# Gathering neighbour rows in the order of neighbour counts, with maxima and index lists scattered through DRAM

## The diff under test

The nodes of a graph are ranked by falling number of neighbours (up to 25). VectorE makes two 0/1 tables from the selected keys (`classes`), TensorE sums them into each node's position (`rank`), and VectorE picks it out (`place`). GpSimd scatters each node's list of 25 indices and its own number to that position in DRAM, and SyncE loads the sorted lists. Tile t then gathers `SLOTS[t]` slots for nodes of similar count, 122 per graph. Only if a tile's first node has more neighbours than slots, the rest is fetched and merged one at a time. The maxima are scattered by node number to DRAM and loaded again for the first layer. GpSimd scatters the last maxima of a graph before the lists of the next. Selection runs one graph further ahead. `kinds` has one buffer instead of two, and the adjacency is loaded a second time for it.

The diff, cut to its core:

```diff
-GSLOTS = 3
-ALWAYS = 13
-PAIRS = (SAMPLES - ALWAYS) // 2
+
+
+SLOTS = (25, 25, 18, 14, 12, 11, 9, 8)
+
+FIRST = (0, 25, 50, 0, 25, 50, 14, 37)
+FREED = (-1, 0, -2, 1, 2, 3, 1, 2)
+GROWS = 68
+KINDS = SAMPLES + 1
...
-        blank = nc.dram_tensor("blank", [P, 2 * PAIRS * C], F32, kind="Internal").ap()
+        lists = nc.dram_tensor("lists", [N, KINDS], U32, kind="Internal").ap()
+        agg_rows = nc.dram_tensor("agg_rows", [N, C], F32, kind="Internal").ap()
...
+        gath = sb("gath", [P, GROWS * C], F32)
+        spare = sb("spare", [P, C], F32)
+        larger = sb("larger", [P, C], F32)
...
+            def load_kinds(g, t, first=False):
+
+                if not first:
+                    sp.wait_ge(kinds_sb, 8 * g + (t - 2 if t >= 3 else (-1, 0, -2)[t]))
                     sp.sem_inc(sp_turn, 1)
-                sp.dma_start(raw[:, t % 2, :], adj_v[g, t]).then_inc(adj_in[t % 2], 16)
+                sp.dma_start(kraw[:, t % 3, :], adj_v[g, t]).then_inc(kraw_in[t % 3], 16)
+
+            def load_lists(g, q):
+                sp.wait_ge(listed, 16 * T * (g + 1))
+                sp.sem_inc(sp_turn, 1)
+                sp.dma_start(order[q][:, :, :], lists.rearrange("(t p) s -> p t s", p=P)).then_inc(lists_in, 16)
+
+            def load_agg(g, first=False):
+                if not first:
+
+                    sp.wait_ge(hnT_ps, 6 * g)
+                    sp.sem_inc(sp_turn, 1)
+                    sp.wait_ge(rest_ready, 8 * g - 6)
+                    sp.sem_inc(sp_turn, 1)
+                sp.wait_ge(agg_scattered, 16 * T * (g + 1))
+                sp.sem_inc(sp_turn, 1)
+                sp.dma_start(hn[:, :, :], agg_rows.rearrange("(t p) c -> p t c", p=P)).then_inc(agg_in, 16)
...
+            def iteration(g, q, left=3):
+                o = 1 - q
+                if left >= 1:
+                    for t in range(3):
+                        load_kinds(g + 1, t)
+                if left >= 2:
+                    load_adj(g + 2, 5)
+                    load_adj(g + 2, 6)
                     sp.wait_ge(h0T_ps, g + 1)
                     sp.sem_inc(sp_turn, 1)
                     load_x0(g + 2, q)
-                if ahead >= 1:
-                    for t in range(5, T):
-                        load_adj(g + 1, t)
-                if ahead >= 2:
-                    load_adj(g + 2, 0)
+                    load_adj(g + 2, 7)
+                if left >= 3:
+                    for t in range(3):
+                        load_adj(g + 3, t)
+                if left >= 1:
+                    for t in range(3, 6):
+                        load_kinds(g + 1, t)
+                if left >= 2:
                     sp.wait_ge(reduced, 8 * g + 8)
                     sp.sem_inc(sp_turn, 1)
                     store_h0(g + 2, q)
-                    load_adj(g + 2, 1)
-                    load_adj(g + 2, 2)
-                    load_adj(g + 2, 3)
-                    load_adj(g + 2, 4)
+                if left >= 3:
+                    load_adj(g + 3, 3)
+                    load_adj(g + 3, 4)
+                if left >= 1:
+                    for t in range(6, T):
+                        load_kinds(g + 1, t)
+                    load_agg(g + 1)
+                if left >= 2:
+                    load_lists(g + 2, q)
...
+            def gather_slot(q, t, s, dst):
+                return nc.gpsimd.indirect_dma_start(
+                    out=dst, out_offset=None, in_=h0_rows[q][:, :],
+                    in_offset=bass.IndirectOffsetOnAxis(ap=order[q][:, t, s:s + 1], axis=0))
+
+            def scatter_lists(g, q):
+
+                pool.wait_ge(position_ready, g + 1)
+                pool.sem_inc(pool_turn, 1)
+                for t in range(T):
+                    nc.gpsimd.indirect_dma_start(
+                        out=lists[:, :], out_offset=bass.IndirectOffsetOnAxis(ap=position[q][:, t:t + 1], axis=0),
+                        in_=idx[q][:, t, :], in_offset=None,
+                    ).then_inc(listed, 16)
+
+            def scatter_best(g, q, t):
+
+                pool.wait_ge(reduced, 8 * g + t + 1)
+                pool.sem_inc(pool_turn, 1)
                 nc.gpsimd.indirect_dma_start(
-                    out=gath[:, t % GSLOTS, s * C:(s + 1) * C], out_offset=None, in_=h0_rows[q][:, :],
-                    in_offset=bass.IndirectOffsetOnAxis(ap=idx[:, t, s:s + 1], axis=0),
-                ).then_inc(gathered[t % GSLOTS], 16)
-
-            def gather(g, q, first=False):
+                    out=agg_rows[:, :], out_offset=bass.IndirectOffsetOnAxis(ap=order[q][:, t, SAMPLES:KINDS], axis=0),
+                    in_=best[:, t, :], in_offset=None,
+                ).then_inc(agg_scattered, 16)
+
+            def gather_tile(g, q, t, first):
+
+                slots = SLOTS[t]
+                if t < 6 and not (first and t < 3):
+                    pool.wait_ge(reduced, 8 * g + FREED[t])
+                pool.sem_inc(pool_turn, 1)
+                for s in range(slots):
+                    row = FIRST[t] + s
+                    gather_slot(q, t, s, gath[:, row * C:(row + 1) * C]).then_inc(gathered[t], 16)
+                if slots == SAMPLES:
+                    return
+
+                beyond = pool.value_load(order[q][0:1, t, slots:slots + 1], min_val=0, max_val=N)
+                with pool.If(beyond < N):
+                    head = gath[:, FIRST[t] * C:(FIRST[t] + 1) * C]
+                    pool.wait_ge(gathered[t], 16 * slots * (g + 1))
+                    pool.sem_inc(pool_turn, 1)
+                    steps = {"n": 0}
+
+                    def link(ins):
+                        steps["n"] += 1
+                        ins.then_inc(spare_used, 1)
+                        pool.wait_ge(spare_used, steps["n"])
+                        pool.sem_inc(pool_turn, 1)
+
+                    for s in range(slots, SAMPLES):
+                        gather_slot(q, t, s, spare[:, :]).then_inc(spare_in, 16)
+                        pool.reg_add(spare_count, spare_count, 16)
+                        pool.wait_ge(spare_in, spare_count)
+                        pool.sem_inc(pool_turn, 1)
+
+                        link(nc.gpsimd.tensor_tensor(larger[:, :], head, spare[:, :], ALU.subtract))
+                        link(nc.gpsimd.tensor_scalar(larger[:, :], larger[:, :], 0.0, None, ALU.is_gt))
+                        link(nc.gpsimd.tensor_tensor(head, head, larger[:, :], ALU.mult))
+                        link(nc.gpsimd.tensor_scalar(larger[:, :], larger[:, :], -1.0, 1.0, ALU.mult, ALU.add))
+                        link(nc.gpsimd.tensor_tensor(spare[:, :], spare[:, :], larger[:, :], ALU.mult))
+                        link(nc.gpsimd.tensor_tensor(head, head, spare[:, :], ALU.add))
+                    pool.sem_clear(spare_used)
+                pool.sem_inc(rest_done, 1)
+
+            def gather(g, q, first=False, last=False):
 
                 pool.wait_ge(h0_stored, 16 * g + 16)
...
+                pool.sem_inc(pool_turn, 1)
+                pool.wait_ge(lists_in, 16 * g + 16)
+                for t in range(T):
+                    gather_tile(g, q, t, first)
+                    if 3 <= t < T - 1:
+                        scatter_best(g, q, t - 3)
+                for t in range(4, T):
+                    scatter_best(g, q, t)
+                if not last:
+                    scatter_lists(g + 1, 1 - q)
+
+            scatter_lists(0, 0)
             gather(0, 0, first=True)
             with pool.Fori(0, (B - 2) // 2) as pair:
                 gather(pair * 2 + 1, 1)
                 gather(pair * 2 + 2, 0)
-            gather(B - 1, 1)
+            gather(B - 1, 1, last=True)
...
-            def copy_kinds(g, q, t):
-                act.wait_ge(adj_in[t % 2], 16 * (4 * g + t // 2 + 1))
-                nc.scalar.copy(kinds[q][:, t, :], raw[:, t % 2, :]).then_inc(kinds_sb, 1)
+            def copy_kinds(g, t):
+                act.wait_ge(kraw_in[t % 3], 16 * ((3, 3, 2)[t % 3] * g + t // 3 + 1))
+                nc.scalar.copy(kinds[:, t, :], kraw[:, t % 3, :]).then_inc(kinds_sb, 1)
...
                 nc.scalar.copy(ideg, psC[:, :]).then_inc(ideg_sb, 1)
-                if ahead >= 2:
+                if left >= 2:
                     normalise0(g + 2, q)
+                if left >= 1:
                     act.wait_ge(mask_ready, 3 * g + 3)
-                    copy_kinds(g + 2, q, 0)
+                    for t in range(3):
+                        copy_kinds(g + 1, t)
                 elu(g, 1)
                 split(g, 1)
-                if ahead >= 2:
-                    copy_kinds(g + 2, q, 1)
-                    copy_kinds(g + 2, q, 2)
+                if left >= 1:
+                    for t in range(3, 6):
+                        copy_kinds(g + 1, t)
                 elu(g, 2)
-
-            copy_kinds(0, 0, 0)
+                if left >= 1:
+                    for t in range(6, T):
+                        copy_kinds(g + 1, t)
...
+            def classes(g):
+
```

(228 more changed lines are left out.)

120 lines of the change are left out of this document (45 added, 75 removed).

## The program it belongs to

```python
# per graph, 8 graphs: x 1024 x 128 f32, adj 1024 x 1024 int32 (0 or 1), nodes with low numbers have more neighbours
def _L0_gnn_ref(A, X, W, b):                      # N = 1024, S = 25
    mask = A != 0
    scores = jnp.where(mask, -jnp.arange(N), -inf)
    vals, idx = jax.lax.top_k(scores, S)          # the first 25 neighbours of each node
    valid = vals > -inf
    feats = jnp.where(valid[..., None], jax.vmap(lambda x, i: x[i])(X, idx), -inf)
    agg = feats.max(axis=2)
    degree = mask.sum(axis=-1)
    agg = jnp.where((degree <= S)[..., None], jnp.maximum(agg, 0.0), agg)
    return relu(concat([X, agg]) @ W + b)
...
h = relu(layernorm(x)); x = x + _L0_gnn_ref(adj, h, ...)   # maximum over neighbours
h = relu(layernorm(x)); x = x + _L1_gnn_ref(h, adj, ...)   # attention, softmax over axis 1, elu
h = relu(layernorm(x)); x = x + _L2_gnn_ref(h, adj, ...)   # attention, softmax over the last axis
h = relu(layernorm(x)); x = x + _L3_gnn_ref(h, ..., adj, adj)  # two relational convolutions, elu
```

## Baseline

| | us |
|---|---|
| median of 3 runs | 2077.16 |
| lowest, highest | 2073.48, 2078.78 |
| the profiled execution's own time | 2074.24 |
| its span in the profile | 2072.4 |
| VectorE busy | 1622.5 (78%) |
| GpSimd busy | 1455.8 (70%) |
| TensorE busy | 983.7 (47%) |
| ScalarE busy | 676.0 (33%) |
| mean granted TensorE clock | 0.778 |

### One profiled run, no edit

One profiled execution on the slowest core, in us unless ns is written; L12 is line 12 of the kernel. 1 busy time (PEld: TensorE's weight loads), 2 busy tenths in 40 slices (PEclk: granted clock), 3 DMA queues, 4 the chain that ended last, 5 costly groups with the idle time before them and its releaser, 6 DMA issues.

```text
span 2072.4 us, 18268 instructions
## 1 busy us (share of the span) xinstructions
PE 983.7 (47%) x5254; PEld 648.4 (31%) x5254; DVE 1622.5 (78%) x2542; ACT 676.0 (33%) x1118; POOL 1455.8 (70%) x1437
## 2 busy tenths in 40 slices
PE   0000053546535554364545465274555555375576
PEld 0000031433325232352325232252425232353363
DVE  8636797879969689888978789898888799774563
ACT  2001043333324333342433334242433343241443
POOL 5777777777778777777778777777777777774000
PEclk9999987777767768686777778687677787586888
DMA  4355533464253633444343643434333533334000
GB/s 146 83 62 97 110 82 49 61 94 122 72 60 47 108 111 71 58 88 98 103 58 53 96 125 71 60 78 114 104 57 52 98 114 71 49 56 60 0 1 11
DMA packets 92723, 157.96 MB, mean 76 GB/s; under 512 B 25334, under 2 KB 59132, under 8 KB 92604
## 3 DMA queue, kind: packets, MB, share of 16 engines
q0 software_dynamic: 47936, 104.95, 32.1%
q1 hardware_dynamic: 44668, 51.66, 7.6%
HBM read 147.33 MB, written 9.18 MB: 76 GB/s over the span
## 4 chain that ended last, share of the span: by engine, by line
POOL 55%; issue 23%; DVE 11%; PE 6%; DMA 3%; ACT 2%; POOLq 1%; DVEq 0%; ACTq 0%
POOL gath L322 54%; DMA gath<-blank 3%; DVE top L606 3%; DVE key L608 2%; PE psA L908 1%; DVE agg L631 1%; PE psB L986 1%; PE psA L950 1%; DVE score L660 1%; DVE key L595 1%; DVE hcT L716 1%; PE psB L877 0%; POOL gath L351 0%; ACT score L454 0%; DVE stats L569 0%
## 5 line engine op out<-in xcount | busy, mean ns | idle before, releaser
L322 POOL DMA_INDIRECT gath<-h_rows,idx x1392 | 1433.1, 1030 | 440.1 <-issue 422.9
L631 DVE TENSOR_REDUCE agg<-gath 128x128 f32<-128x3200 f32 x64 | 356.4, 5574 | 262.9 <-DMA gath<-h_rows,idx 137.7
L606 DVE MAX8 top<-key 128x8 f16<-128x1024 f16 x256 | 307.9, 1219 | 6.1 <-DVE key L595 2.0
L383 ACT ACTIVATE prob<-score,negmax 128x1024 f32<-128x1024 f32 x128 | 147.0, 1149 | 346.8 <-DVE negmax L660 223.6
L608 DVE MATCH_REPLACE8 key<-top,key 128x1024 f16<-128x1024 f16 x192 | 231.3, 1207 | 0.0
L986 PE MATMUL psB<-prob,gz 128*128 128x512 f32 x256 | 140.1, 680 | 164.9 <-ACT gz L393 164.9
L877 PE MATMUL psB<-ident,hn 128*128 128x128 f32 x192 | 52.2, 428 | 270.2 <-ACT hn L422 253.0
L908 PE MATMUL psA<-mask,score 128*128 128x512 bf16 x768 | 169.4, 379 | 1.6 <-ACT score L454 1.6
L422 ACT ACTIVATE hn<-xs,shift,root 128x128 f32<-128x128 f32 x168 | 66.9, 480 | 235.1 <-DVE shift L582 235.1
L950 PE MATMUL psA<-gn,probT 128*128 128x128 f32 x1024 | 135.0, 290 | 0.0
L950 PEld LDWEIGHTS psA<-gn,probT 128*128 128x128 f32 x1024 | 129.4, 206 | 0.8
(11 more groups left out here) (126 smaller groups left out, 1758.5 us busy)
## 6 DMA issues: line engine op xcount, KB each, us to landing
raw<-in_adj_dram SPq DMA_DIRECT2D x64, 512.0 KB, 5.0
gath<-h_rows,idx POOLq DMA_INDIRECT x1392
h<-in_x_dram SPq DMA_DIRECT2D x8, 512.0 KB, 5.3
h_rows<-h SPq DMA_DIRECT2D x8, 512.0 KB, 3.9
xs<-in_x_dram SPq DMA_DIRECT2D x8, 512.0 KB, 4.5
gath<-blank POOLq DMA_DIRECT2D x8, 512.0 KB
out_dram<-xs SPq DMA_DIRECT2D x8, 512.0 KB, 3.2
gath<-blank POOLq DMA_DIRECT2D x6, 640.0 KB
```

What stands on the lines that cost most here:

```text
L322: nc.gpsimd.indirect_dma_start(out=gath[:, t % GSLOTS, s * C:(s + 1) * C], out_offset=None, in_=h0_rows[q][:, :], in_offset=bass.IndirectO ...
L383: nc.scalar.activation(prob[:, t % 2, :], score[:, t % 2, :], ACT.Exp, bias=negmax[:, t:t + 1], scale=-1.0, accum_out=total[:, t:t + 1]).t ...
L606: last_pass[t] = step(V.max(top[:, t, eight], keys))
L631: V.tensor_reduce(out=agg[:, t, :], in_=gath[:, slot, :].rearrange("p (s c) -> p c s", c=C), axis=AX_X, op=ALU.max).then_inc(reduced, 1)
```

## Forecast, written ahead of the run

GpSimd's issuing of gathers was taken to bound the kernel: graph 1's gathers from 309 us, six periods of 206 and a last reduction at 1,718, then 50 us of convolutions and a 168 us body give 1,936 us, range 1,895 to 1,990.

## Measured

The edit saved 6.8% of the run time.

| | before | after |
|---|---|---|
| median of four runs, us | 2077.97 | 1935.51 |
| lowest, highest | 2073.48, 2080.23 | 1934.74, 1939.18 |
| span in the profile | 2072.4 | 1937.1 |

The ratio is 0.932, with a 95% interval of 0.9301 to 0.934: 142 us less.

The account below looks back on a forecast made before the run.

Parts of the forecast that it names:

- The period itself: Spacing from one graph's gathers to the next: six periods of 206 us lead from graph 1 to graph 7.
- GpSimd binds, with 204 to 209 us per graph: GpSimd's issuing of 122 gathers and 16 scatters per graph, 184 us at 1.33 each, plus 20 to 25 us without issues.
- The guess that a scatter costs what a gather does: On GpSimd, each of the 16 scatters per graph was priced like a gather, at 1.33 us.
- A hand-over of 20 to 25 us: Between graphs GpSimd issues nothing: last landing and reduction, scatters, lists written and loaded, SyncE's load behind second-convolution copies.
- VectorE would not bind: Per graph, reductions shrink by 17 us, classes and places add about 3: VectorE 182 us busy and 12 waiting.
- The first gather at 115 us: At the start, it must follow all eight selections and a DRAM trip: about 115 instead of 21 us.
- last reduction at 1,718 us: Graph 7's last reduction, after gathers of graph 1 begin near 309 us and six periods of 206 pass.
- 50 us of convolutions: After the last reduction, convolutions of graph 6 take 50 us before the last body of 168 us.
- The strongest way to a slower kernel: A rank tile with more neighbours than slots: 11 to 17 serial rows add about 70 us per graph, near 2,400 us.

## Afterwards

### Why the prediction was right

The prediction was 1,936 us for a measured 1935.51. Its account of what bounds the kernel held, but that the number fits to a microsecond is luck: two of its terms, the end of the last reduction and what follows it, were off by about 20 us each and cancelled. The period itself was taken as 206 us and measured as 211.

**The main cause.** A loop whose longest part is GpSimd's issuing of gathers sets the period of a graph, before and after, and the change issues 122 gathers per graph where there were 174. Before, GpSimd waited for other engines only 17 us in the whole execution. After, GpSimd's gathers are 56.6% of the chain of waits in the middle of the kernel (725 to 1363 us), and the loop also has a hand-over: the lists are scattered to DRAM and loaded again. With the sorting kept but 174 gathers per graph, the kernel took 2503.81 us. So the 52 gathers that are gone are worth 568 us (70.6 us of the mean period, 1.36 us each), and the sorting by itself costs 423 us against 2081.09 us for the kernel before, measured beside it: by the profiles 95 us in a later start and 333 us in seven periods (282.8 for 235.3 us). The gain of 146 us against those runs, 142 in the first comparison, is what is left of the two. VectorE's smaller reductions are not the cause: with 174 slots its busy time was 12 us per graph more, and the period grew by 71.

**GpSimd binds, with 204 to 209 us per graph, 184 of them for 138 issues at 1.33 us (true, and a little short).** From the first gather of one graph to that of the next lay 212.5 us in the middle of the kernel: 21.6 us without an issue at the hand-over, 2.2 us of waiting for the last maxima, and 188.7 us for 138 issues, 1.37 us each where I took 1.33 from the kernel before. The guess that a scatter costs what a gather does was good: 998 and 1055 ns for the two kinds of scatter, 1058 for a gather. The mis-sized term is the price of one issue, 5 us per period: from the first gather of graph 1 to that of graph 7 a period took 210.9 us and not 206. That put the first gather of graph 7 at 1566 us and not 1545; it would have been 29 us late, but graph 1 had begun at 301 and not 309, as its hand-over took only 5.3 us.

The Trainium skill, "Perfetto Trace Analysis", section "What 'DMA-bound' means", calls this case bound by the sequencer of the DMA: the issuing engine's track is solid with slices, and they are descriptor generation, not data. The trace agrees for the stretches of gathers: most issues followed one another by 0.30 us, and the share of the DMA engines was 0.32 in the period of 212.5 us. In the hand-over the track stood empty.

**A hand-over of 20 to 25 us, with SyncE's load of the lists behind the copies of the adjacency kinds (true for five of seven).** In five hand-overs GpSimd issued nothing for 21.6 to 22.4 us, in the first for 5.3 and in the last for 10.0. The size was an estimate with no row under it. The last of eight lists was issued at 1127.20 us, the load at 1142.12, behind two loads that wait for ScalarE's copies at 1138.68. With the load moved ahead in SyncE's queue alone the kernel took 1878.88 us, 57 less; with the lists scattered ahead of the last maxima alone 1938.19 us, no less. The wait was in SyncE's program order and not in GpSimd's. So the prediction's sum comes out, but the 12 scatters behind the last gather, which it adds in a row with the rest, ran beside the landing of that gather and 25 us of VectorE's work (from 1114.0 us) that ScalarE's copies followed.

The Trainium skill, "DMA: Bandwidth & Descriptors", section "Anatomy of one DMA — SWDGE (gpsimd) path", says of DMA engines that they do not wait on semaphores: any such wait happens on the issuing sequencer before dispatch. The section is on GpSimd's DMAs; the trace shows the same for SyncE's queue. The load was issued 14.9 us after the last list, 12.7 us later than with its place moved ahead, and landed 6.05 us after its issue.

**VectorE would not bind, 182 us busy and 12 waiting (busy time true, waits too small).** It was busy 183.2 us in a period of 212.5, and its waits for others than gathers were 130.5 us in 1400, some 20 per period. Its own floor, shown when the load of the lists came early, is 203.8 us: 182.2 us busy, some 18 us of waits for ScalarE and TensorE (55.3 us in 608), and small gaps. That did not touch the time of the change, since 203.8 is below 212, but it is why only 57 us were to be had from hand-overs shorter by 88 us in all, and why that order together with the lists scattered first gave nothing more (1879.61 us).

**The first gather at 115 us (true).** It came at 113.96, since the lists need all eight selections of graph 0 (the first list was issued at 98.5 us). The graphs' bodies start 23.6 us later than before and not 93 later, as the first graph has only 122 gathers: with 174 they started 94.9 us later.

**The end: last reduction at 1,718 us and 50 us of convolutions (both off).** The last reduction ended at 1738.7, 21 us late by the longer periods. From there the last body was 27.8 us away and not 50. No row stands under the 50 us. In a body that carries selections for a later graph the stretch was 42 us (1115.9 to 1158.2); the next to last body has none to do. The two misses cancel by luck, and the total is nearer than the terms were.

**The strongest way to a slower kernel** was a tile with more neighbours than slots, which would add gathers one at a time. It did not come about: 976 gathers are 8 times 122.

### What to carry to other kernels

Where one engine's issuing of DMAs sets the period, count issues: every gather taken away or added was worth its full price (here 1.36 us of the period). The bytes hardly mattered: a scatter of 104 B rows kept GpSimd 998 ns, a gather of 512 B rows 1058. Issues that run beside a longer wait are hidden: eight scatters that were done some 5 us earlier changed nothing. A trip through DRAM in such a loop costs its latency, and its load waits for everything that stands ahead of it in the queue of the engine that issues it; put it ahead of transfers whose waits end late. Before shortening such a hand-over further, add up the next engine's busy time and its waits for others: here that floor was 8 us away.

### What the runs showed of the hardware that was not expected

Slots without any neighbour all read one and the same row of zeros. The queue of GpSimd's DMAs on the page with 122 and then with 174 slots per graph (packets, MB, share of 16 engines):

```profile
q0 software_dynamic: 35328, 69.08, 14.3%
```

```profile
q0 software_dynamic: 48640, 96.37, 31.7%
```

With 122 slots the packets took 0.143 x 16 x 1937.1 = 4,432 us, 0.125 us each. With 174 they took 0.317 x 16 x 2500.6 = 12,683 us. The 13,312 more packets, all of them reads of the row of zeros (no node of those tiles has a neighbour left for them), took 8,251 us, 0.62 us each, five times as long. That they are slow because they read one row was not tried by itself. The kernel before has 174 gathers too, and so as many reads of the row of zeros, but among others:

```profile
q0 software_dynamic: 47936, 104.95, 32.1%
```

That is 0.321 x 16 x 2072.4 = 10,644 us, 0.222 us each: again well above the 0.125 us with 122 slots, though some of these packets are copies of zeros. Why it stays below the 12,683 us is open. On 16 engines 32 such packets of one gather take 1.24 us, close to the 1.36 us of its issue. They did not hold up the issue: GpSimd was busy 1.04 us per indirect DMA in the period with 174 slots and 1.07 with 122. But a tile's last gather landed later, 7.3 us after its issue for 3.7.
